# Expert layer one: new order of GpSimd, gate, bias and exit work, and three equal parts of 342 columns

### Which function is being tuned?

```python
def _L0_ffn_ref(x, ...):
    xf = jnp.fft.rfft(x, axis=1, norm='ortho')                 # 513 frequencies of each of 2 rows
    xf_ri = jnp.concatenate([xf.real, xf.imag], axis=-1)
    h = xf_ri @ pin_w + pin_b                                  # 1026 columns x 128
    logits = h @ router_w + router_b
    topk_logits, topk_idx = jax.lax.top_k(logits, TOP_K)
    topk_w = jax.nn.softmax(topk_logits, axis=-1)
    hid = jax.nn.gelu(jnp.einsum('bfd,edh->befh', h, w1) + b1[None, :, None, :], approximate=False)
    all_out = jnp.einsum('befh,ehd->befd', hid, w2) + b2[None, :, None, :]
    all_out = jnp.swapaxes(all_out, 1, 2)
    sel = jnp.take_along_axis(all_out, topk_idx[..., None], axis=2)
    moe_out = jnp.sum(sel * topk_w[..., None], axis=2)
    of = moe_out @ pout_w + pout_b
    oc = jax.lax.complex(of[:, :, :D], of[:, :, D:])
    ot = jnp.fft.irfft(oc, n=S, axis=1, norm='ortho')
    ...                                                        # layer norm of ot, + residual

h = h + _L0_ffn_ref(_layernorm(h, axis=-1), ...)
h = h + _L1_attn_ref(_layernorm(h, axis=-1))
h = h + _L1_ffn_ref(_layernorm(h, axis=-1), ...)               # expert layer two: no biases
```

### Which lines change?

Expert layer one's parts become three of 342 columns instead of 512, 256 and 258 (the projection in keeps its own parts). Of the high parts, DVE makes those of hidden chunk 3 of every part where it made all four chunks of the third part. GpSimd splits the first two W2 ahead of `base` and the routing power; expert 2's weights are asked for before the gates are stored, the second layer's gates are stored later. Gate turning and expert biases move within the steps of experts 0 and 1. In the last expert the parts come in order, GpSimd adds all parts before it splits next-layer weights, and both batches are projected and biased before the first is transformed back.

```diff
@@ -43,7 +43,8 @@
-PARTS = (((0, HALF), (HALF, HALF // 2), (HALF * 3 // 2, NF - HALF * 3 // 2)), ((0, HALF), (HALF, HALF)))
+PIN_PARTS = ((0, HALF), (HALF, HALF // 2), (HALF * 3 // 2, NF - HALF * 3 // 2))
+PARTS = (tuple((NF // 3 * k, NF // 3) for k in range(3)), ((0, HALF), (HALF, HALF)))
 GROUPS = (FC * 3, FC * 2)
@@ -52,14 +53,16 @@
 DOWN_RING = 4
-TURN_BANK = (4, 5, 0)
-BIAS_BANK = 5
+TURN_BANK = (3, 4, 5)
+BIAS_BANK = (5, 4, 5)
 BIASES = ((0, 512), (512, 512), (1024, 2))
...
-LAST_ORDER = ((0, 2, 1), (0, 1))
+ORDER = ((0, 1, 2), (0, 1))
+LAST_ORDER = ((0, 1, 2), (0, 1))
+OUT_ROWS = (4, 5, 6, 7, 1, 2, 3, 0)
 ROUTER_AT = 384
@@ -527,16 +534,17 @@
             sp.dma_start(gate_w, a["gate_w"]).then_inc(gate_inputs, 16)
+            load_weights(2)
             sp.wait_ge(wsel_t_ready, 3)
...
             load_gate(0, 1)
-            load_weights(2)
-            sp.wait_ge(wsel_ready, 2)
-            sp.dma_start(gates_dram[1][:], wsel_g).then_inc(gates_stored[1], 16)
             for e in range(2, E):
...
                 load_gate(0, e)
+                if e == 4:
+                    sp.wait_ge(wsel_ready, 2)
+                    sp.dma_start(gates_dram[1][:], wsel_g).then_inc(gates_stored[1], 16)
             load_weights(E + 1)
@@ -675,14 +683,20 @@
                 K, n = NPARTS[layer], layer * E + e
+                last = layer == 0 and e == E - 1
+                if last:
+                    for k in range(K):
+                        add_out(layer, e * K + k)
                 if n + 2 < 2 * E:
...
                     split_w1(n + 2, e % 2)
-                add_out(layer, e * K)
+                if not last:
+                    add_out(layer, e * K)
                 if n + 1 < 2 * E and n:
                     split_w2(n + 1)
-                for k in range(1, K):
-                    add_out(layer, e * K + k)
+                if not last:
+                    for k in range(1, K):
+                        add_out(layer, e * K + k)
@@ -698,16 +712,16 @@
-            pool.wait_ge(gap_ready, 1)
-            pool.tensor_tensor(odds[:], euler[:], gap[:], ALU.pow).then_inc(odds_ready, 1)
+            for n in range(2):
+                split_w2(n)
             pool.wait_ge(ln_ready, 2 * NT)
...
             pool.tensor_tensor(base[:], base[:], ln_b[:].unsqueeze(1).broadcast_to([P, NT, D]), ALU.add).then_inc(base_f_ready, 1)
-
-            for n in range(2):
-                split_w2(n)
+            pool.wait_ge(gap_ready, 1)
+            pool.tensor_tensor(odds[:], euler[:], gap[:], ALU.pow).then_inc(odds_ready, 1)
+
             for e in range(E):
@@ -818,7 +832,7 @@
                     act.activation(values, values, ACT.Gelu, **bias).then_inc(hidden_ready[layer], 1)
-                    if layer == 0 and k == 2:
+                    if layer == 0 and c == FC - 1:
                         continue
@@ -828,16 +842,23 @@
             hidden(0, 0, 2)
-            hidden(0, 1, 0)
-            hidden(0, 1, 1)
             for i in range(3):
...
                 act.copy(wsel_t[:, 4 * i * P:4 * i * P + n], bank[TURN_BANK[i]][0:E, 0:n]).then_inc(wsel_t_ready, 1)
+
+            def place_biases(i):
+
+                first, n = BIASES[i]
+                act.wait_ge(biases_done, i + 1)
+                act.copy(acc_f[:, first:first + n], bank[BIAS_BANK[i]][:, 0:n]).then_inc(acc_biased, 1)
+
+            hidden(0, 1, 0)
+            place_biases(0)
+            place_biases(1)
+            hidden(0, 1, 1)
+            place_biases(2)
             hidden(0, 1, 2)
-            for i, (first, n) in enumerate(BIASES):
-                act.wait_ge(biases_done, i + 1)
-                act.copy(acc_f[:, first:first + n], bank[BIAS_BANK][:, 0:n]).then_inc(acc_biased, 1)
             for e in range(2, E):
@@ -1033,12 +1055,14 @@
                     high = hid_hi[layer][:, c, first:first + n]
-                    if layer == 0 and k == 2:
-                        dve.wait_ge(hidden_ready[0], piece(0, e, 2, c) + 1)
+                    if layer == 0 and c == FC - 1:
+                        dve.wait_ge(hidden_ready[0], piece(0, e, k, c) + 1)
                         dve.tensor_copy(high, values).then_inc(hid_hi_last, 1)
-                        dve.wait_ge(hid_hi_last, e * FC + c + 1)
+                        dve.wait_ge(hid_hi_last, e * NPARTS[0] + k + 1)
+                    elif layer == 0:
+                        dve.wait_ge(hid_hi_ready[0], (e * NPARTS[0] + k) * (FC - 1) + c + 1)
                     else:
-                        dve.wait_ge(hid_hi_ready[layer], (e * 2 + k) * FC + c + 1)
+                        dve.wait_ge(hid_hi_ready[1], piece(1, e, k, c) + 1)
                     dve.tensor_tensor(hid_lo[layer][:, c, first:first + n], values, high, ALU.subtract).then_inc(hid_lo_ready[layer], 1)
@@ -1066,9 +1090,6 @@
-            for k in (1, 2):
-                hidden_low(0, 0, k)
-
             def low_steps(layer, begin):
@@ -1084,9 +1105,9 @@
             dve.tensor_tensor(gap[:], top8[:, :, 1:2], top8[:, :, 0:1], ALU.subtract).then_inc(gap_ready, 1)
+            hidden_low(0, 0, 1)
             for t in range(FT):
                 dve.max_index(idx8[:, t, :], top8[:, t, :], logits[:, t, :]).then_inc(idx_ready, 1)
-            hidden_low(0, 1, 0)
             dve.wait_ge(idx_ready, FT)
@@ -1110,27 +1131,30 @@
             weights_of(choice[:], share[:], FT, wsel_f, route, 4, wsel_ready)
+            hidden_low(0, 0, 2)
+            hidden_low(0, 1, 0)
+            hidden_low(0, 1, 1)
+            scale_out(0, 0)
+            scale_out(0, 1)
+            hidden_low(0, 1, 2)
+            scale_out(0, 2)
             dve.wait_ge(gate_inputs, 2 * 16)
-            hidden_low(0, 1, 1)
             dve.tensor_copy(gate_no, gate_i).then_inc(gates, 1)
...
             dve.tensor_tensor(wsel_g, gate_no[:, 0, :], gate_no[:, 1, :], ALU.add).then_inc(wsel_ready, 1)
-            hidden_low(0, 1, 2)
-            for n in range(3):
-                scale_out(0, n)
             low_steps(0, 1)
...
                 dve.wait_ge(of_done, 2 * b + 1)
+                dve.tensor_tensor(of[:, b, 4:8], got[1], pout_b[:, 1:2, :].broadcast_to([P, 4, D]), ALU.add).then_inc(of_ready, 1)
+                dve.wait_ge(of_done, 2 * b + 2)
                 dve.tensor_tensor(of[:, b, 0], got[0][:, 0, :], pout_b[:, 0, :], ALU.add).then_inc(of_ready, 1)
                 dve.tensor_tensor(of[:, b, 1:4], got[0][:, 1:4], pout_b[:, 1:2, :].broadcast_to([P, 3, D]), ALU.add).then_inc(of_ready, 1)
-                dve.wait_ge(of_done, 2 * b + 2)
-                dve.tensor_tensor(of[:, b, 4:8], got[1], pout_b[:, 1:2, :].broadcast_to([P, 4, D]), ALU.add).then_inc(of_ready, 1)
@@ -1138,7 +1162,8 @@
-            biased(0)
+            for b in range(B):
+                biased(b)
@@ -1171,8 +1196,6 @@
                 unfold(b)
-                if b == 0:
-                    biased(1)
                 statistics(4 + 2 * b, b, ot)
@@ -1445,8 +1468,6 @@
                         pe.wait_ge(hid_lo_ready[layer], piece(layer, e, k, c) - FC + 1)
-                    if (layer, e, k, c) == (0, 1, 2, 0):
-                        pe.wait_ge(wsel_t_ready, 3)
                     product3(up_bank(layer, e, k, c)[:, 0:n], (w1_hi[e % 2][:, w], w1_lo[e % 2][:, w]), (x_hi[:, x], x_lo[:, x])).then_inc(hidden_done[layer], 1)
@@ -1468,9 +1489,9 @@
                 for e in range(begin, E):
-                    for k in (LAST_ORDER[layer] if e == E - 1 else range(NPARTS[layer])):
+                    for i, k in enumerate(part_order(layer, e)):
                         down(layer, e, k)
-                        up_part(layer, e + 1, k)
+                        up_part(layer, e + 1, i)
@@ -1500,8 +1521,6 @@
                 for t in range(FT):
-                    if t == 8:
-                        pe.wait_ge(hid_lo_ready[0], piece(0, 1, 1, 0) + 1)
                     mm = pe.transpose(bank[TURN_BANK[t // 4]][0:E, P * (t % 4):P * (t % 4 + 1)], wsel_f[:, t, :], ident[:])
@@ -1509,37 +1528,38 @@
                 first, n = BIASES[i]
-                if i == 0:
-                    pe.wait_ge(wsel_t_ready, 3)
-                else:
-                    pe.wait_ge(acc_biased, i)
-                pe.matmul(bank[BIAS_BANK][:, 0:n], b2[:], wsel_t[:, first:first + n], start=True, stop=True).then_inc(biases_done, 1)
+                if i == 2:
+                    pe.wait_ge(acc_biased, 1)
+                pe.matmul(bank[BIAS_BANK[i]][:, 0:n], b2[:], wsel_t[:, first:first + n], start=True, stop=True).then_inc(biases_done, 1)
...
             down(0, 0, 0)
+            turn_weights()
             up_part(0, 1, 0)
+            pe.wait_ge(wsel_t_ready, 3)
+            expert_biases(0)
+            expert_biases(1)
             down(0, 0, 1)
+            expert_biases(2)
             up_part(0, 1, 1)
-            turn_weights()
-            pe.wait_ge(wsel_t_ready, 1)
+            pe.wait_ge(acc_biased, 2)
             down(0, 0, 2)
-            expert_biases(0)
             up_part(0, 1, 2)
```

(19 more changed lines are left out.)

### Where does the old version spend its time?

How to read it: one execution, slowest core, us unless ns; L and a number is a source line. 1 busy time by engine, 2 the same in 40 slices (tenths; PEclk the granted TensorE clock), 3 DMA queues, 4 the chain that set the end, 5 groups by cost and what they waited for, 6 DMA issues and landing times.

```text
span 657.8 us, 12627 instructions
## 1 busy us (share of the span) xinstructions
PE 568.1 (86%) x4907; PEld 468.8 (71%) x4907; DVE 392.3 (60%) x1112; ACT 320.5 (49%) x618; POOL 227.6 (35%) x302
## 2 busy tenths in 40 slices
PE   3367899999999999889791689999866999999996
PEld 2355687888887887679671568888664889788885
DVE  2446677777777767602844246776578734555664
ACT  2144645444545544424341437767303543777773
POOL 9970122121112111131105337466511200346652
PEclk9869999999999999999986779999986999999999
DMA  5225455544455545000000053223000000433221
GB/s 170 71 62 137 98 128 131 133 107 97 102 121 134 129 107 136 28 3 1 1 8 0 1 153 108 69 85 120 17 1 0 1 1 1 129 101 93 93 68 32
DMA packets 29359, 48.97 MB, mean 74 GB/s; under 512 B 5201, under 2 KB 18457, under 8 KB 29250
## 3 DMA queue, kind: packets, MB, share of 16 engines
q1 hardware_dynamic: 29300, 48.17, 28.4%
HBM read 21.87 MB, written 1.12 MB: 35 GB/s over the span
## 4 chain that ended last, share of the span: by engine, by line
PE 57%; POOL 16%; issue 11%; DVE 9%; ACT 5%; DMA 2%; POOLq 0%; SPq 0%; DVEq 0%; ACTq 0%
PE bank L1329 11%; PE bank L1288 7%; PE bank L1233 6%; PE bank L1234 6%; PE bank L1235 6%; PE bank L1314 5%; PE bank L1315 5%; PE bank L1584 4%; POOL arena L669 4%; POOL arena_r L572 4%; ACT arena_r L824 2%; POOL arena_r L657 2%; ACT bank L820 1%; DVE ln L893 1%; POOL w_hi L644 1%
## 5 line engine op out<-in xcount | busy, mean ns | idle before, releaser
L1042 DVE TENSOR_TENSOR arena_r<-bank,arena_r 128x512 fp32r<-128x512 f32 (+2 forms) x160 | 93.3, 585 | 85.2 <-ACT arena_r L824 84.0
L933 DVE CUSTOM_DVE_ANT_0 arena<-bank,arena 128x128 f32<-128x128 f32 (+3 forms) x128 | 62.9, 491 | 33.3 <-PE bank L1288 20.0
L1288 PE MATMUL bank<-arena_r 128*128 128x512 f32 (+1 forms) x192 | 76.6, 400 | 2.4 <-DVE max_part L935 1.3
L776 ACT ACTIVATE arena<-bank 128x512 f32<-128x512 f32 (+3 forms) x120 | 54.9, 469 | 44.9 <-PE bank L1315 43.1
L820 ACT ACTIVATE bank<-bank,b 128x512 f32<-128x512 f32 (+2 forms) x96 | 48.6, 525 | 52.3 <-PE bank L1235 52.2
L1233 PE MATMUL bank<-arena_r,qk_lo 128*128 128x512 f32 (+2 forms) x160 | 58.1, 363 | 17.1 <-issue 16.8
L1314 PE MATMUL bank<-arena_r 128*128 128x512 f32 x192 | 69.4, 362 | 2.5 <-ACT arena L776 1.6
L824 ACT CAST arena_r<-bank 128x512 fp32r<-128x512 f32 (+1 forms) x128 | 68.3, 533 | 4.1
L1315 PE MATMUL bank<-arena_r 128*128 128x512 f32 x192 | 66.6, 347 | 0.0
L626 POOL TENSOR_SCALAR_AFFINE_SELECT arena<-arena 128x128 f32<-128x128 f32 x88 | 25.7, 292 | 109.3 <-ACT arena L776 106.1
L1235 PE MATMUL bank<-arena_r,qk_lo 128*128 128x512 f32 (+2 forms) x160 | 57.4, 359 | 0.0
(11 more groups left out here) (208 smaller groups left out, 1299.7 us busy)
## 6 DMA issues: line engine op xcount, KB each, us to landing
arena_r<-arena SPq DMA_DIRECT2D x80, 256.0 KB, 4.5
arena<-gates_f SPq DMA_DIRECT2D x8, 576.0 KB, 4.1
arena_r<-qk_lo SPq DMA_DIRECT2D x16, 256.0 KB, 5.2
w<-in_w_f SPq DMA_DIRECT2D x16, 256.0 KB, 4.2
w<-in_w_g SPq DMA_DIRECT2D x16, 256.0 KB, 4.7
arena<-gates_g SPq DMA_DIRECT2D x8, 512.0 KB, 4.2
inverse<-in_inverse SPq DMA_DIRECT2D x1, 896.0 KB
fwd_pair<-in_fwd_pair SPq DMA_DIRECT2D x1, 768.0 KB
```

The source lines that it names most:

```text
L933: dve.tensor_tensor_reduce(masked_rows[:, 0:width], sm[m % 2][:, 0:width], mask_w[:, HALF - width:], 1.0, -3.0e38, ALU.add, ALU.max, to).t ...
L1042: dve.tensor_tensor(hid_lo[layer][:, c, first:first + n], values, high, ALU.subtract).then_inc(hid_lo_ready[layer], 1)
L1288: pe.matmul(sm[m % 2][:, 0:cols], query_hh[b][:, P * j:P * (j + 1)], key_hl[b][:, HALF * c:HALF * c + cols], start=True, stop=True).then_i ...
```

### How fast was the old version?

| | |
|---|---|
| profiled execution | 659.47 us, span 657.8 us |
| TensorE matmul / DVE / ScalarE / GpSimd busy | 568.1 / 392.3 / 320.5 / 227.6 us |
| TensorE's granted clock 340 to 360 us, 360 to 380, 380 to 400, 400 to 460 (share of full) | 0.62, 0.78, 0.83, 1.00 |
| TensorE busy in the same windows of 20 us | 8.43, 12.88, 17.16, 18.3 to 19.2 us |
| GpSimd's two sums of 128x2048 ahead of the first W2 split (353.71 and 358.28 us) | 4.49 us each |
| ScalarE's high-part copy, 256 and 512 columns | 0.37, 0.59 us |
| starts of two 258-column products in a row, full clock | 400.34, 400.46 us |

### Faster or slower?

The edit saved 3.6% of the run time.

The changed kernel takes 636.22 us (median; 635.93 to 636.48) against 659.54 us for the kernel before: ratio 0.9642, 95% interval 0.9625 to 0.9658, 23.3 us faster. The profiled execution after took 636.17 us, its span is 634.5 us, 23.3 us shorter than before.

A forecast was written before the change was run, and what follows sets the result against it. Around the change TensorE was taken to wait for weights before being short of work. Gains of 17 us (opening), 8 (steps) and 3 (exit) sum to 28: 659.4 - 28 = 631 us, 80% range 624 to 640.

The forecast's parts named there:

- the opening: Up to the steady steps: they begin near 370 us instead of 387.14, 17 us gained, range 10 to 22.
- the steps: Steady expert steps: equal parts remove most of TensorE's waiting for DVE's low parts, 1.2 us x 6.5 experts, 8 us.
- the exit: After the last expert: all adds before next-layer splits and both biases on DVE before the unfolding, 3 us gained.
- the 16.78 us hole: TensorE idle before expert 0's first down product, until GpSimd's W2 split; early splits remove it almost whole.
- Expert 2's earlier load: In the opening: loading expert 2's weights ahead of the gate store takes back about 2 us of costs.
- The way to the other side: Equal parts with TensorE at the lower granted clock: 10 us more per expert, 65 us in all, 705 us.

### Why the time was about right and the cause of it was not

The kernel went from 659.5 to 636.2 us, 631 had been forecast, with 17 us in the opening, 8 in the steps and 3 at the exit. Measured at the marks: 12.6, 6.5 and 4.1 us.

- **The main cause of the gain is the new order of DVE, ScalarE and TensorE in the opening.** Put alone into the kernel before, with the old parts and GpSimd's old order, it gave 643.6 us, 15.7 of the 23.3 us. The routing (logits, gap, weights) comes ahead of expert 0's low parts on DVE, the gates are turned right after the first down product, and the biases are taken within the steps. GpSimd's queue had waited for the gap, so its sums and splits moved up 7 us and the hole ahead of the first down product shrank from 16.78 to 9.35 us; the gates' turning moved from 377.78 to 362.88 us. With only the routing put back behind the low parts, the changed kernel took 644.2 us, 8.0 us more. Where the gates are turned and the biases taken was not tried apart.
- **The splits go ahead, so the 16.78 us hole, TensorE's idle time ahead of the first down product, goes almost whole and 17 us are gained: this step failed.** The hole did go, but at its price: with GpSimd's old order put back, a hole of 8.86 us returned and the kernel still took 636.5 us against 636.2. GpSimd's new order alone in the kernel before was not run; in the nearest run, with the routing put back behind the low parts, the first down product waited for DVE's logits until 364.07 us, 1.1 us ahead of the 365.21 of before, with the splits long done. The forecast moved 14 us of GpSimd's work into a time in which GpSimd was idle and left DVE's work of that time as it was. There DVE normalises and folds batch 1, on the path to TensorE's transform: 2.41 us became 6.06, and the two fold additions went from 0.68 to 4.59 and 4.98 us. The transform started 9.9 us later than before (342.88 against 332.98 us).
- **The collision is shown by moving one thing.** With the two sums taken later, and the splits left early, the fold additions took 0.67 and 0.68 us again and the kernel 627.5 us, 8.8 us less. Part of that is TensorE's clock: the transform of batch 1 took 3.8 us instead of 6.6. Against GpSimd's old order (636.5 us), early splits and late sums together are worth 9 us, some 2.5 of it the same clock. How much of it is the splits' place was not tried: the old order also has the sums ahead of the splits and beside the routing's small operations. With the sums late, the routing power ended at 348.7 us and the split of a W2 takes 2.3, so an estimate from these rows has the first W2 ready at 351.0 us behind the power too, ahead of the first down product at 351.72. The splits' own harm, 3.65 us on the normalising, was not tried apart.
- A collision of this kind could have been read in the kernel before: the normalising of batch 0 took 2.14 us, that of batch 1 2.41, and only beside the latter was GpSimd writing its padding (323.56 to 324.42 us).
- The Trainium skill's page "SBUF — State Buffer", section "Who interferes with whom", states that a DVE instruction with two SBUF inputs contends with a GpSimd instruction that reads SBUF, and calls the port pair that the two share an exclusive lock. The trace agrees: each two-input fold ends 0.5 us after a sum of 4.55 or 4.83 us ends, and the operation on a PSUM bank and one SBUF tile takes 0.74 us with and without.
- **The steps: right, a little too large.** Equal parts were to take 1.2 us off each of 6.5 experts, 8 us. With the old parts back the steps were at 12.72 us again and the kernel 6.0 us slower. An expert gained 1.4 us (12.72 to 11.31; 72 products at 0.157 us are 11.3 us, so TensorE is the limit now), but over five steps and less in the first: 6.5 us.
- **Expert 2's earlier load, which was to take back 2 us: no gain.** With it behind the gates again the kernel took 635.2 us.
- **The exit: right, 4.1 us instead of 3.** From expert 6's third add to the transform back 13.21 us became 10.40, and 1.33 us fell in DVE's stretch behind it, where the biasing of batch 1 no longer stands. It was not run alone, but it doesn't hang on the parts: from expert 6's third add to the attention's first score product the kernel before took 38.0 us, the changed kernel 33.8, the changed kernel with the old parts 33.8, and the one with the opening order alone, whose exit is the old one, 39.0 (with its transform back at the lower clock).
- The gains don't add up exactly: 15.7 for the opening order alone, 6.0 for the parts and 4.1 for the exit are 25.8 us, 2.5 more than measured. The opening order reaches expert 1's third add at 387.85 us by itself and at 389.59 with everything. A transform of batch 1 at the lower clock, below, is a likely share of that; it was not isolated.
- The way to the other side, equal parts at the lower granted clock, didn't come: 1.00 from 360 to 460 us.

So 631 came out near 636 in part by luck, because two errors met: an opening order that was worth more than the forecast gave it, and a collision on DVE that was left out. The smallest gains that the forecast allowed for the opening and the steps, 10 and 3 us, would with its 3 us for the exit give 643 us, not the 640 at which its range ends.

### What carries over to other kernels?

When work is moved into an engine's idle time, ask what the engine that shares its memory path does there: between DVE and GpSimd, look for operations of DVE on SBUF alone that lie on the path, and put GpSimd's long sums beside work of DVE that reads PSUM. An early finish of a product's operands is worth no more than the latest input of that product and of the work right behind it allows; here the routing's weights, which the gates' turning needs, were ready at 377.7 us, 12.6 us after the first split, because on DVE's queue they stood behind low parts that had themselves waited 18.9 us for products made after that split, and moving the routing ahead gave the larger gain. The waits here show as long operations, not as idle time (0.68 us became 4.59 with none ahead of it), so compare the mean duration of one shape between two stretches.

### What did the runs show of the hardware that was not expected?

- Very small operations wait as long as large ones: nine columns of two SBUF tiles took 4.29 us beside a sum of GpSimd and 0.17 us without.
- The search for the indices on DVE did not wait: 0.16 us each beside the sum at 348 to 353 us in the kernel with GpSimd's old order, as before.
- TensorE's granted clock in the transform of batch 1 differed between kernels with the same transform: 0.60 from 333 to 340 us with GpSimd's old order and equal parts, although TensorE had been busy 5.66 of the 6 us ahead of it (granted clock there 0.61), and 1.00 from 332 to 337 us in the kernel with the opening order alone and old parts. That is the level of 1.2 against 2.4 GHz: a pair of 256-column products takes 0.85 against 0.43 us from start to start, some 2.5 us over the transform. It ran at the lower rate in the changed kernel too, and at the higher one with the sums moved later.
